# A new slot table for every piece of work around an attention kernel's scores and value sums

### What does this kernel compute?

```python
x = x + dynamic_conv(group_norm(x))       # block 0: f, pooled maxima, per-image 3x3 kernels, y, out
x = x + window_attention(group_norm(x))   # block 1: 8x8 windows, 8 heads of 16, each sees 3x3 windows
...
qkv  = xf @ w_qkv.T + b_qkv
attn = einsum('bhxyqd,bhxykd->bhxyqk', q * scale, k9)     # k9: the 9 windows around a window
attn = softmax(where(vmask, attn, -1e9), axis=-1)
out  = einsum('bhxyqk,bhxykd->bhxyqd', attn, v9) @ w_proj.T + b_proj
```

### What does the change do?

The formulas for slots (`every`, `norm`, `MT_SLOT`, ...) give way to a table `PLAN` for each g, the row maxima get a table `MAX_AT` of how many stand in each slot, and the sums with values get a table `OUT_AT`, with the slots (0 to 3 in the following step) of one or two runs for each step in place of up to three parts. The last step's sums are no longer made at the end of their unit but between the scores of the first step of the next unit. Placing the row maxima becomes a piece with its own slot. The normalising that overwrites `xn` waits for the value products too, as these now stand in later slots.

```diff
-OUT_PARTS = 3
-OUT_FIRST = [(), (), (0,), (1, 2)]
-OUT_OTHER = [(), (0,), (1,), (2,)]
...
-STATS_0 = every(64.5, 0.5, [("ST", 0, k) for k in range(CHUNKS)]) + [(76, ("GM", 0)), (78, ("GV", 0))]
-PM_0 = every(70, 3, [("PM", r) for r in range(K)])
-STATS_EARLY = every(0, 0.7, [p for _, p in STATS_0[:CHUNKS]]) + every(7, 1, [p for _, p in PM_0]) + [(7, ("GM", 0)), (9, ("GV", 0))]
-FRONT_L0 = (
-    every(10.5, 1, [("XN0", r) for r in range(K)]) + [(11, ("PN", 0))]
-    + every(18, 2, [("F", k) for k in range(CHUNKS)]) + [(21, ("A", 0)), (21, ("A", 1)), (22, ("DYN", 0))]
-    + every(40, 3, [("Y", 0), ("Y", 1)])
-    + every(46, 1.7, [("O", n) for n in range(8)])
-    + every(49, 2, [("ST", 1, k) for k in range(CHUNKS)])
-    + [(60, ("GM", 1)), (64, ("GV", 1))] + every(65.5, 1, [("XN1", b) for b in range(BANDS)])
...
-    return every(first, gap, [("V", g, k) for k in range(V_STEPS)])
...
-MT_SLOT = 71
-MAX_FIRST, MAX_LAST = 10, 67
-norm = lambda b: every((4 * BAND_END[b] + 4) % N_EXP, 0.7, [("NP" if BAND_END[b] == N_STEPS else "N", b, n) for n in range(N_PARTS)])
-P_01 = [(38, ("P", 0, 0)), (40, ("P", 0, 1)), (69, ("P", 1, 0)), (71, ("P", 1, 1))]
-P_2 = [(11, ("P", 2, 0)), (14, ("P", 2, 1))]
-COPY = [(20, ("COPY", 0))]
...
+PLAN = {
+    0: {
+        "NP": [1.5, 4, 6.1, 14.1, 17.4, 18.5],
+        "P2": [20, 23.7],
+        "XN0": [9.9, 10, 10.6],
+        "PN": [11.3],
+        "F": [10.7, 12.3, 15.8, 18, 25.5, 26.2],
+        "A": [11.3, 13.2],
+        "DYN": [18.5],
+        "COPY": [28.3],
+        "N0": [28.5, 28.7, 28.8, 35.4, 36, 48.1],
+        "Y": [27.5, 28.2],
+        "O": [29.5, 31.1, 35.5, 38, 40.2, 42.3, 45.6, 49.6],
+        "ST1": [34.3, 36.1, 43.4, 45.8, 47.9, 50.5],
+        "N1": [57.9, 59.1, 60, 63.4, 67, 70.8],
+        "GM1": [56.8],
+        "GV1": [58],
+        "XN1": [59, 65.3, 71.7],
+        "QK0": [62.1, 65.4, 66.9, 69.9, 74.1, 77.4],
+        "PLACE": [69.5],
+        "MT": [72.1],
+    },
+    1: {
+        "NP": [1.3, 1.7, 15.9, 18.6, 18.8, 26.4],
+        "V": [3, 5.4, 11.6, 19.9, 31.9],
+        "N0": [28.5, 28.9, 30.6, 32.6, 36.2, 40.7],
+        "QK1": [36.6, 43.5, 48.2, 52.6, 56.1, 65.1],
+        "QM": [40, 49, 50.8, 59, 75.3, 75.6],
+        "P0": [50.9, 60.3],
+        "N1": [59.1, 60.5, 67.2, 71.6, 71.9, 72],
+        "ST0": [45.5, 52.3, 54.9, 61.2, 65.1, 67.7],
+        "PLACE": [70.1],
+        "P1": [74.4, 76.5],
+        "PM": [76.3, 78, 79.4],
+        "MT": [72.1],
+        "GM0": [70.4],
+        "GV0": [79.2],
+    },
+}
+MAX_AT = {
+    0: [
+        0, 0, 0, 0, 0, 0, 0, 0, 0, 0, 0, 0, 3, 3, 0, 2, 3, 0, 0, 3,
+        0, 1, 0, 3, 0, 3, 3, 3, 3, 2, 1, 2, 1, 3, 3, 2, 2, 1, 2, 2,
+        1, 2, 1, 2, 0, 3, 0, 3, 3, 0, 1, 0, 2, 1, 0, 1, 0, 0, 1, 1,
+        2, 0, 1, 2, 0, 0, 3, 0, 3, 0, 0, 0, 0, 0, 0, 0, 0, 0, 0, 0,
+    ],
+    1: [
+        0, 0, 0, 0, 0, 0, 0, 0, 0, 0, 0, 0, 0, 0, 3, 0, 1, 2, 2, 1,
+        2, 1, 2, 1, 2, 0, 2, 0, 3, 1, 2, 3, 1, 1, 2, 1, 3, 3, 3, 1,
+        2, 2, 1, 1, 1, 2, 2, 1, 0, 3, 2, 0, 3, 2, 0, 2, 0, 3, 0, 2,
+        0, 3, 0, 0, 0, 3, 0, 3, 0, 3, 0, 0, 0, 0, 0, 0, 0, 0, 0, 0,
+    ],
+}
+OUT_AT = {
+    0: [(1, 3), (1, 2), (0, 3), (2,), (1,), (2, 3), (0,), (1, 2), (1,), (3,), (3,), (3,), (2,), (1,), (1, 3), (1,), (3,), (3,), (3,), (1,)],
+    1: [(3,), (1,), (1, 3), (1,), (1, 2), (2,), (0, 2), (1, 3), (1, 2), (0,), (1,), (1,), (2,), (2,), (3,), (3,), (3,), (1, 3), (1, 3), (1,)],
+}
...
+def pieces_of(g, kinds):
...
+            made.append((int(slot), slot, piece))
...
-def max_steps_at(slot):
-    if not MAX_FIRST <= slot < MAX_LAST:
-        return range(0)
-    span, n = MAX_LAST - MAX_FIRST, slot - MAX_FIRST
-    return range(N_MAX * n // span, N_MAX * (n + 1) // span)
+def max_steps_at(g, slot):
+    done = sum(MAX_AT[g][:slot])
+    return range(done, done + MAX_AT[g][slot])
...
-                if n >= 2:
+                if N_EXP * u + n >= 2:
                     pe.wait_ge(s_ex, N_EXP * u + n - 1)
                 t = score[n % 2]
                 for kc, qc, cnt, at in blocks:
...
                         last = mm(t[:, at:at + cnt * M], row_tokens(k, kb, kp, kc, 2), row_tokens(q, b, qp, qc, cnt))
                 last.then_inc(s_sc, 1)
-            def output_step(u, s, g, odd, thirds=range(OUT_PARTS)):
-                if not thirds:
-                    return
+            def output_step(u, s, g, odd, run, runs):
                 kind, b, blocks, side = STEPS[s]
                 first_of_band = s == 0 or STEPS[s - 1][1] != b
                 last_of_band = s + 1 == N_STEPS or STEPS[s + 1][1] != b
-                if 0 in thirds:
+                if run == 0:
                     pe.wait_ge(s_ex, N_EXP * u + HG * (s + 1))
                     if first_of_band:
                         pe.wait_ge(s_left, START + BANDS * u + b)
-                if 0 in thirds and g == 0 and s == len(PAIR_STEPS):
+                if run == 0 and g == 0 and s == len(PAIR_STEPS):
                     pe.wait_ge(s_vs, 16 * len(H_ROWS) * (u + 2))
                 todo = []
                 for kc, qc, cnt, at in blocks:
...
                         if hi > lo:
                             todo.append((bank, lo - A_COLS * bank, hi - lo, at + (lo - qc) * (PAIR if kind == "pair" else M), kc))
                 for n, (bank, c0, cnt, at, kc) in enumerate(todo):
-                    if n * (OUT_PARTS - 1) // (len(todo) - 1) not in thirds:
+                    if n * runs // len(todo) != run:
                         continue
                     if kind == "pair":
                         w, tile = cnt * PAIR, v_tile_pair(b, kc)
...
                     for j in range(HG):
                         rows = slice(CM * j, CM * j + D + 1)
                         last = mm(cols(rows), v_tok[odd][:, tile, g * HG + j, :], probs[s % 2][:, j, at:at + w], starts, last_of_band)
-                if OUT_PARTS - 1 in thirds:
+                if run == runs - 1:
                     last.then_inc(s_pv, 1)
             def phase(part, it, a, g, odd):
...
                         slot = HG * s + j
                         score_step(u, s, j, g)
                         if part != "last":
-                            for n in max_steps_at(slot):
+                            for n in max_steps_at(g, slot):
                                 max_step(u + 1, n, 1 - g)
                         for p in pieces_at(part, g, slot):
                             piece(p, part, it, a, g)
                         if s > 0:
-                            output_step(u, s - 1, g, odd, OUT_FIRST[j] if s - 1 in (0, *BAND_END) else OUT_OTHER[j])
-                output_step(u, N_STEPS - 1, g, odd)
+                            runs = OUT_AT[g][s - 1]
+                            for n in range(len(runs)):
+                                if runs[n] == j:
+                                    output_step(u, s - 1, g, odd, n, len(runs))
+                        elif part != "open":
+                            runs = OUT_AT[1 - g][N_STEPS - 1]
+                            for n in range(len(runs)):
+                                if runs[n] == j:
+                                    output_step(u - 1, N_STEPS - 1, 1 - g, odd if g == 1 else 1 - odd, n, len(runs))
+                if part == "last":
+                    output_step(u, N_STEPS - 1, g, odd, 0, 1)
                 for p in pieces_at(part, g, END):
...
-                if j == 0:
-                    act.wait_ge(s_pv, START + N_STEPS * u + max(s - 1, 0))
+                if j == 0 and N_STEPS * u + s >= 2:
+                    act.wait_ge(s_pv, START + N_STEPS * u + s - 1)
...
-                        n = misc("first" if part == "open" else part, it, ("QK", 1, CHUNKS - 1))
+                        before = [("QK", 1, CHUNKS - 1), ("V", 0, V_STEPS - 1)]
+                        if part == "open":
+                            n = max(misc("first", it, p) for p in before)
+                        else:
+                            n = max(misc(part, it, p) for p in before)
                         dve.wait_ge(s_full, n)
...
+                if kind == "PLACE":
+                    return place_max(2 * a + g + 1)
...
-                        for n in max_steps_at(slot):
+                        for n in max_steps_at(g, slot):
                             max_step(u + 1, n)
-                        if slot == MAX_LAST:
-                            place_max(u + 1)
```

More of the change, by code:

```diff
@@ L151 @@
 END = N_EXP
-def every(first, gap, pieces):
-    return [(int(first + gap * n), p) for n, p in enumerate(pieces)]
-STATS_0 = every(64.5, 0.5, [("ST", 0, k) for k in range(CHUNKS)]) + [(76, ("GM", 0)), (78, ("GV", 0))]
-PM_0 = every(70, 3, [("PM", r) for r in range(K)])
-STATS_EARLY = every(0, 0.7, [p for _, p in STATS_0[:CHUNKS]]) + every(7, 1, [p for _, p in PM_0]) + [(7, ("GM", 0)), (9, ("GV", 0))]
-FRONT_L0 = (
-    every(10.5, 1, [("XN0", r) for r in range(K)]) + [(11, ("PN", 0))]
```

(76 more changed lines are left out.)

### What did one profiled run look like?

The page is one execution under the profiler, slowest core; times in us unless marked ns, Lnnn a source line. Parts: engine busy times, 40 slices in busy tenths (PEclk is TensorE's granted clock), DMA queues, the critical chain, the costliest instruction groups (busy, mean ns, idle before and its releaser), DMA issues.

```text
span 5561.1 us, 124599 instructions
## 1 busy us (share of the span) xinstructions
PE 5055.2 (91%) x50182; PEld 2268.4 (41%) x50182; DVE 3877.7 (70%) x8391; ACT 3297.1 (59%) x6689; POOL 1154.4 (21%) x1484
## 2 busy tenths in 40 slices
PE   6899899999999999999999999989999999999898
PEld 2344444444444444444444444444444444444443
DVE  4576776676776767767767667777677777676774
ACT  1566665666655566655656565666566665666665
POOL 1221121221222212212112122222121122221120
PEclk9999999999999999999999999999999999999999
DMA  2234324234232343332432423433324423334322
GB/s 57 42 61 76 69 52 72 42 70 76 53 68 47 61 76 64 57 58 51 76 70 53 73 43 66 76 60 60 58 51 76 76 53 67 51 58 76 69 43 41
DMA packets 185392, 340.39 MB, mean 61 GB/s; under 512 B 69376, under 2 KB 119168, under 8 KB 180720
## 3 DMA queue, kind: packets, MB, share of 16 engines
q1 hardware_dynamic: 184816, 332.42, 33.1%
HBM read 38.85 MB, written 37.75 MB: 14 GB/s over the span
## 4 chain that ended last, share of the span: by engine, by line
PE 68%; DVE 13%; SPq 8%; ACT 4%; DMA 3%; issue 2%; POOL 1%; DVEq 0%; POOLq 0%; ACTq 0%
PE score L630 17%; PE misc L630 16%; PE mxp L630 16%; PE acc_a L630 12%; DVE max_pair L1049 7%; PE acc_b L630 6%; SPq L454 4%; SPq L455 4%; DMA k_rows<-split_h 3%; ACT split_h L859 2%; DVE rest L1014 1%; DVE turned L1068 1%; ACT probs L893 1%; DVE att L1078 1%; ACT rest L864 1%
## 5 line engine op out<-in xcount | busy, mean ns | idle before, releaser
L893 ACT ACTIVATE probs<-score 128x512 f32<-128x512 f32 (+2 forms) x5120 | 2609.6, 532 | 1491.7 <-PE score L630 1461.1
L1049 DVE TENSOR_REDUCE max_pair<-mxp 128x1 f32<-128x384 f32 (+1 forms) x3840 | 2022.8, 574 | 820.9 <-PE mxp L630 810.8
L630 PE MATMUL score<-q_rows,k_rows 104*128 104x256 bf16 (+3 forms) x9216 | 1831.7, 276 | 63.0 <-ACT probs L893 51.8
L630 PE MATMUL mxp<-k_rows,q_rows 96*128 96x384 bf16 (+3 forms) x10752 | 1612.1, 281 | 195.7 <-DMA k_rows<-split_h 115.6
L630 PEld LDWEIGHTS score<-q_rows,k_rows 104*128 104x128 bf16 x9216 | 688.6, 99 | 1360.8 <-ACT probs L893 660.2
L630 PE MATMUL acc_a<-probs,v_tok 128*17 128x256 f32 (+4 forms) x15360 | 1077.3, 351 | 8.8
L630 PEld LDWEIGHTS mxp<-k_rows,q_rows 96*128 96x128 bf16 (+1 forms) x10752 | 671.5, 106 | 616.8 <-DVE max_pair L1049 224.9
L577 POOL TENSOR_TENSOR split_l<-rest,split_m 128x384 bf16<-128x384 f32 x384 | 350.9, 914 | 833.8 <-DVE split_m L1017 434.7
L630 PE MATMUL acc_b<-probs,v_tok 128*17 128x256 f32 (+2 forms) x8704 | 503.7, 303 | 0.0
L1049 DVE TENSOR_REDUCE max_side<-mxp 128x2 f32<-128x384 f32 (+1 forms) x768 | 369.5, 506 | 188.8 <-PE mxp L630 188.7
L630 PEld LDWEIGHTS acc_a<-probs,v_tok 128*17 128x17 f32 x15360 | 263.1, 96 | 500.2 <-issue 354.5
(11 more groups left out here) (78 smaller groups left out, 3145.2 us busy)
## 6 DMA issues: line engine op xcount, KB each, us to landing
q_rows<-split_h SPq DMA_DIRECT2D x768, 72.0 KB, 2.5
k_rows<-split_h SPq DMA_DIRECT2D x768, 72.0 KB, 2.6
x_in<-in_x SPq DMA_DIRECT2D x32, 1152.0 KB, 6.7
k_rows<-split_m SPq DMA_DIRECT2D x512, 72.0 KB, 2.6
q_rows<-split_m SPq DMA_DIRECT2D x512, 72.0 KB, 2.5
out<-x_old SPq DMA_DIRECT2D x96, 384.0 KB, 2.8
v_tok<-v_tok SPq DMA_DIRECT2D x256, 102.0 KB, 5.1
k_rows<-split_l SPq DMA_DIRECT2D x256, 72.0 KB, 2.6
```

Of the source, the lines that this page charges most:

```text
L630: return nc.tensor.matmul(o, lhsT, rhs, start=start, stop=stop, skip_group_check=True)
L893: nc.scalar.activation(probs[s % 2][:, j, 0:w], score[n % 2][:, 0:w], ACT.Exp).then_inc(s_ex, 1)
L1049: nc.vector.tensor_reduce(dst, src, AX.X, ALU.max, negate=True).then_inc(s_mr, 1)
```

### How fast was the old version?

| | before |
|---|---|
| time, median of 3 runs | 5548.02 us (5544.24 to 5550.66) |
| time of the profiled execution | 5562.85 us |
| its span | 5561.1 us, mean granted TensorE clock 0.969 |
| PE busy | 5055.2 us, 91% |
| DVE busy | 3877.7 us, 70% |
| ACT busy | 3297.1 us, 59% |
| GpSimd (POOL) busy | 1154.4 us, 21% |
| share of PE in the chain that ended last | 68% |
| PE idle before the value products (misc<-v_w,xn) | 27.7 us |
| PE idle before the scores | 63.0 us |
| products of the value sums (acc_a, acc_b) | 24,064, in groups of 8 |
| mean DVE time of one row maximum (max_pair) | 574 ns |

### What was expected?

TensorE, busy 91% of the span, was taken to bound the kernel. 5548 - 230 - 160 - 20 + 140 gave about 5280 us, called 5290 for scores kept from ScalarE, between 5170 and 5420 with 8 chances in 10.

### Faster or slower?

Run time went down by 10.2%.

| | before | after |
|---|---|---|
| median | 5546.13 us (5542.59 to 5550.66) | 4980.61 us (4978.65 to 4989.75) |
| ratio after / before | | 0.8983 (95%: 0.8967 to 0.9000) |
| profiled execution, its span | 5562.85, 5561.1 us | 4979.36, 4977.6 us |
| granted clock, mean | 0.969 | 0.977 |
| PE busy | 5055.2 us, 91% | 4586.1 us, 92% |

What follows compares the result with a forecast made beforehand.

Steps and rivals of the forecast that it cites:

- waits that go: TensorE's waits for rows, group means, transposes of the maxima, value and query products shrink as these move slots: together -230 us.
- joined runs of sums: Sums with values go from about 46 runs a unit to 26 or 27: 19.5 joins x 0.13 x 64 = -160 us.
- the last sums of a unit: At each unit's end, they no longer wait for the last exponential: 0.3 us for each of 64 units, -20 us.
- waits given back: Slots with three maxima against three banks: a third wait once for VectorE's reduction, 0.43 us each, +140 us.
- The terms on waiting: TensorE's waits: -230 us shrinking, -20 us at unit ends, +140 us for reductions, and 10 us for scores kept from ScalarE.
- the group means: Their product stands six slots behind its last statistics instead of one, freeing about 35 of 51.3 us of waiting.
- the transposes of the maxima: No other small product stands in the slot before them, freeing about 60 of 64.6 us of waiting.
- waiting for rows: Row maxima begin in slot 12 or 14, not 10, so 115.6 us of waiting shrinks to about 15.
- the value and query products: Small products placed further apart, to give about 35 us of TensorE waiting.
- The row that gave 0.13 us: Profile timing of 192-column first sums: 0.46 us until scores behind them start, 0.33 us with another sum behind.
- 10 us had been allowed: Longer runs of sums may keep scores from ScalarE a little, moving the forecast from about 5280 to 5290 us.

### Why the prediction had the direction and missed the size

The prediction was 5290 us, between 5170 and 5420, and 4981 was measured: faster as forecast, by 565 us where 258 were forecast. It summed waits that go, joined runs of sums, the last sums of a unit, and waits given back.

The step that failed is that PE's busy time was taken as fixed but for the joined runs of sums: the sum has 160 us for it, and it fell by 469.1 us (5055.2 to 4586.1 us) with the same 50,182 products. That alone is 309 us, as much as the whole miss. The terms on waiting come to about -100 us together (-230, -20, +140, +10), and idle time of PE fell by 114.4 us; but this agreement is luck, as the single terms missed in both directions.

Named waits, forecast -230 us. Two of its parts were right: the group means went from 51.3 to 19.9 us, the transposes of the maxima from 64.6 to 3.8 us. Two were wrong. Moving the first maximum from slot 10 to slot 12 or 14 was to leave about 15 of 115.6 us of waiting for rows, but 86.8 stayed. The work is cut into 64 units of 80 slots, a g = 0 and a g = 1 unit for each image. In the g = 0 and the g = 1 unit PE got to its first maximum 1.7 and 0.9 us later on average, as the slots ahead of it became shorter as well (slots 0 to 9 of a g = 1 unit 9.6 to 7.8 us), and the rows themselves came 1.0 and 0.7 us later (first product 9.1 and 11.3 us after the unit's first scores before, 10.1 and 11.9 us after). And the value and query products were to give 35 us: the value products gave 14.6 (27.7 to 13.1), and the query products took 13.7 back (42.4 to 56.1): 33.5 us of the 56.1 stand before a query product that now stands right behind the transposes of the maxima and waits until VectorE has taken them. So about half of what the transposes no longer wait was only handed on.

Joined runs of sums, forecast -160 us at 0.13 us for each of 19.5 joins a unit. The mechanism was right, but a join has no one price. With the sums cut as before in the kernel after, it took 5199.8 us, 219 more, for 1,155 more runs: 0.19 us each, and 0.26 us each in busy time (+303.4 us), as 79.0 us of idle time went. In the kernel before, the new sums alone took 110.3 us off busy time, 0.10 us for each of 1,154 runs, and the time rose by 69 us. The row that gave 0.13 us showed a sum behind a sum against a score behind a sum; it left out the change into the sums.

The last sums of a unit, forecast -20 us, were not tried by themselves: every kernel tried makes them in the next unit.

Given back by maxima that stand three to a slot, forecast +140 us. The sign was wrong: their waits for reductions fell from 68.2 to 15.9 us. That this comes of the table is shown: with the maxima of the kernel after spread evenly, starting three slots later than before the change, these waits were 176.7 us and the kernel took 5336.0 us. What was given back came from ScalarE: the scores' waits for it rose from 51.8 to 118.7 us, where 10 us had been allowed.

The busy 5055 us looked like work that cannot shrink. The Trainium skill says, in "Perfetto Trace Analysis", section "Identifying the Most-Contended Engine", that matmul busy share is no good measure of how near TensorE is to its limit, and that the busy share of weight loads is a better one. This trace agrees: PE was busy for 91% of the span when a tenth of the time could still go, and for 92% after the change, while the weight loads, 50,182 in both, went from 41 to 49% (though in part because they count 2420.5 us busy in place of 2268.4).

The main cause of the 565 us is that PE needs less time for the same products, 469.1 of the 583.5 us by which the span of the profiled execution fell, because the pieces of the next image, the row maxima and the sums were placed to fit one another: put back one at a time in the kernel after, the old pieces cost 642 us, the old maxima 503 and the old cuts of the sums 219. Its largest part sits in the second half of the g = 0 unit, where the crowd was spread. Slots 40 to 79 of that unit fell from 49.2 to 33.1 us on average, while a pair of units fell by 19.0 us and slots 0 to 39 of the g = 0 unit, which took over 56 small products, rose from 43.4 to 44.7 us. Idle time in slots 40 to 79 fell from 4.2 to 1.6 us, time at the lower clock from 6.6 us to none, and changes of PE's stream (from one of scores, maxima, sums and small products to another) from 107 to 74. Before, this stretch had short waits with slow products behind them. The timeline of PE before shows one such place (start, us, instruction, and in brackets the idle time and what ended it), and first the same kind of sums elsewhere, at the full clock:

```profile
2410.97 0.63 PE L630 MATMUL acc_a<-probs,v_tok 128*17 128x256 f32 x8
...
2786.34 0.35 PE L630 MATMUL misc<-mv,gm_sb 128*128 128x1 f32 x2 [1.07 <-DVE mv L934]
...
2787.72 0.96 PE L630 MATMUL mxp<-k_rows,q_rows 96*128 96x384 bf16 x2 [0.41 <-DVE max_pair L1049]
2788.62 1.06 PE L630 MATMUL acc_a<-probs,v_tok 128*17 128x256 f32 x8
```

There is a wait of 1.07 us for the statistics and one of 0.41 us for a reduction, and the sums of 256 columns behind them take 1.06 us instead of 0.63. With only the pieces of the next image put back into their old slots the kernel took 5689.2 us, 709 more, and its slots 40 to 79 were nearly as long as before (46.7 us on average, where the kernel before had 49.2 and the kernel after 33.1).

The gain is no sum of parts either. Alone on the kernel before, the new sums made it slower by 69 us and the new pieces by 185 us; pieces and maxima together, with the sums cut as before, gave 352 of the 565 us; without the maxima's table 68 us were left, and without the pieces' table the kernel was slower than before by 71 us. One link is the start of the maxima. With shorter slots ahead of it, a first maximum in slot 10 stands 3.6 us for rows, and slots 10 to 19 of both units grow from 23.3 to 36.6 us. It is not the only one: with the even maxima started three slots later 148 of the 503 us came back. The Trainium skill tells in "TensorE: Matmul & The Clock Gate", section "HAM oscillation — how this bites in real kernels", how a wait for a DMA throws the work after it back to the half clock, each time around. The trace of the kernel with the maxima evenly from slot 10 again agrees: in slots 10 to 19 of a g = 0 unit it has 11.6 us at the lower clock on average, where the kernel after has 1.8, and its mean clock is 0.952 in all against 0.977.

How the 469.1 us of busy time divide is only partly known. The clock accounts for about 58 us at most (span times what is missing to full clock: 0.031 x 5561.1 = 172 before, 0.023 x 4977.6 = 114 after). From the start of one product to the start of the next, idle time left out, scores took 1294 us before and 1226 after, maxima 1272 and 1151, sums 1379 and 1247, small products 1109 and 961, so each kind takes less. PE's stream changes kind 12,517 times before and 10,076 times after, and the sums put back into their old cuts show that this costs time. It is not the whole cause: with the next image's pieces put back the stream changes 9,924 times, less often than in the kernel after, and PE is busy for 317.0 us more, of which the lower clock is about 110 us at most (mean clock 0.960 over 5677.7 us, 0.977 over 4977.6). What makes the rest of these 317.0 us stays open. The maxima's table alone on the kernel before, and the new pieces with old sums and a later start of the maxima, were not tried.

### What carries over to other kernels?

On engines that work in program order, a table of slots is one object: a part of it that saves time by itself also brings everything behind it forward, and whatever waits for a fixed event (here rows by DMA) must then start later. So a change that shortens a stretch is priced with the next fixed event behind it, and a part of a jointly placed table that is tested alone (here +69 and +185 us) does not show what it is worth in the whole. Where PE is 91% busy by the page, do not take the 9% of idle time for all that can be won: here four fifths of the gain were busy time. How often PE's stream changes kind and what share of the time its weight loads are busy are two things to look at, though the number of changes alone does not explain the gain here.

### What did the runs show of the hardware?

A change of PE's stream is dear: with the sums of four heads in fp32 cut as before, one more run cost 0.19 us (0.26 us of busy time), where two joined groups of 256 columns take 0.98 us. Without the other two tables the same joins gave 0.10 us of busy time each.

The granted clock fell after short waits too. Before the change, with waits of 1.07 and 0.41 us just ahead of it and at its start, there were 10.2 us at the lower level (1.2 GHz, 2787.4 to 2797.7), in most of which PE was busy all the time. Stretches of that part before the change (columns: stretch, length, busy us of PE, PEld, DVE, ACT, POOL, granted clock, DMA share, GB/s):

```profile
2786.00:2788.00 2.00, 1.25 (x8) 0.70 (x8) 2.00 (x5) 1.03 (x2) 0.00 (x0) 0.86 0.00 0
2788.00:2792.00 4.00, 4.00 (x26) 0.85 (x25) 2.68 (x9) 0.65 (x2) 0.84 (x1) 0.50 0.00 0
2792.00:2796.00 4.00, 4.00 (x36) 2.02 (x34) 2.39 (x7) 1.76 (x3) 0.56 (x1) 0.50 0.00 0
```

After the change a wait of 1.06 us left the clock at 1.00 over its whole stretch (2497.69 to 2505.79). What decides between the two, no run here shows. Its row in the timeline of PE:

```profile
2501.61 0.91 PE L682 MATMUL misc<-xn,qk_w 128*128 128x384 f32 x2 [1.06 <-DVE turned L1091]
```

The kernel with the highest mean clock (0.985, the sums cut as before) was not the fastest, and the lowest clock (0.942) went with the slowest.
